# Last row of a pipelined attention kernel: the two halves of the heads change places

## The diff under test

In row 63, the last, `nth` and `nth_block` turn half 0 into half 1 and the other way round on all engines, from the turning of q to the stores. The first block of scores keeps its bank, so the banks change places too. TensorE's fixed order changes in four places: row 62's second `pv_product` goes ahead of row 63's second `scores`; row 63's first `pv_product` no longer stands between the output products of row 62, and both follow them, half 1 first; the output product of row 63 goes through its quarters in the opposite order. On VectorE the split of row 63's first y stands after the residual of row 62's second half. The order of the calls in the slots of ScalarE, POOL and SyncE stays.

```diff
         def s_bank(b, e):
-            return Y_BANK[e - 2] if not again(b) and e >= 2 else S_BANK[e]
+            return Y_BANK[e - 2] if not again(b) and e >= 2 else S_BANK[nth_block(b, e)]
...
+        def nth(b, n):
+            return 1 - n if last(b) else n
+
+        def nth_block(b, e):
+            return (e + 2) % 4 if last(b) else e
...
             def scores(b, p):
                 if live(b):
+                    second, p = p == 1, nth(b, p)
                     pe.wait_ge(qt_ready[p], b + 1)
                     pe.wait_ge(kt_ready, b + 1)
-                    if p == 1:
+                    if second:
                         pe.wait_ge(q_times_table[0], b + 1)
                     for j in range(PER_KV):
                         e = 2 * p + j // 2
                         if again(b) and j % 2 == 0:
-                            pe.wait_ge(exp_done[e], b)
+                            pe.wait_ge(exp_done[nth_block(b, e)], b)
...
             def out_product(b, n, half):
...
-                    if half == 0:
+                    ends = (0, KC - 1)
+                    if last(b):
+                        n, half = 1 - n, 1 - half
+                        ends = (KC // 2, KC // 2 - 1)
+                        pe.wait_ge(y_ready[half], b + 1)
+                    if not last(b) and half == 0:
                         pe.wait_ge(y_ready[0], b + 1)
-                    if half == 1 or n == 1:
+                    if not last(b) and (half == 1 or n == 1):
                         pe.wait_ge(y_ready[1], b + 1)
...
                 out_product(i - 3, 0, 1)
                 out_product(i - 3, 1, 0)
-                pv_product(i - 2, 0, parity)
+                if not last(i - 2):
+                    pv_product(i - 2, 0, parity)
                 ckv_product(i)
                 out_product(i - 3, 1, 1)
                 scores(i - 1, 0)
                 q_product(i, 1)
                 kv_product(i)
+                if last(i - 1):
+                    pv_product(i - 2, 1, parity)
                 scores(i - 1, 1)
-                pv_product(i - 2, 1, parity)
+                if not last(i - 1):
+                    pv_product(i - 2, 1, parity)
+                if last(i - 2):
+                    pv_product(i - 2, 0, parity)
...
             def exps(b, e):
                 if live(b):
+                    e = nth_block(b, e)
                     p = e // 2
                     act.wait_ge(max_ready[e], b + 1)
                     if again(b):
...
             def turn_q(b, n):
                 if live(b):
+                    second, n = n == 1, nth(b, n)
                     dve.wait_ge(q_done[n], b + 1)
-                    if n == 0:
+                    if not second:
                         dve.wait_ge(k_squared, b + 1)
                         if again(b):
                             dve.wait_ge(q_squared[1], b)
                     else:
-                        dve.wait_ge(q_added[0], b + 1)
-                        dve.wait_ge(q_squared[0], b + 1)
+                        dve.wait_ge(q_added[1 - n], b + 1)
+                        dve.wait_ge(q_squared[1 - n], b + 1)
...
                 maxima(i - 1, 1)
                 add_residual(i - 3, 1)
+                if last(i - 2):
+                    split_y_lo(i - 2, 0)
                 invert(i - 1, 0)
...
-                split_y_lo(i - 1, 0)
+                if not last(i - 1):
+                    split_y_lo(i - 1, 0)
```

More of the change, by code:

```diff
@@ L280, in spread_q @@
                 if live(b):
-                    if n == 1:
-                        sp.wait_ge(qt_ready[0], b + 1)
+                    second, n = n == 1, nth(b, n)
+                    if second:
+                        sp.wait_ge(qt_ready[1 - n], b + 1)
                     elif again(b):
@@ L291, in spread_p @@
                 if live(b):
+                    p = nth(b, p)
                     sp.wait_ge(p_squared[p], b + 1)
@@ L303, in store @@
                 if live(b):
+                    n = nth(b, n)
                     sp.wait_ge(out_added[n], b + 1)
@@ L489, in out_product @@
                                        lambda m, c: wo[:, m, c, n * N2:(n + 1) * N2],
-                                       range(4 * half, 4 * half + 4), (0, KC - 1))
-                    if half == 1:
+                                       range(4 * half, 4 * half + 4), ends)
+                    if ends[1] == 4 * half + 3:
                         mm.then_inc(out_done[n], 1)
@@ L810, in square_q @@
                 if live(b):
+                    second, n = n == 1, nth(b, n)
                     dve.wait_ge(q_added[n], b + 1)
-                    if n == 1:
-                        dve.wait_ge(qt_loaded[0], 64 * (b + 1))
+                    if second:
+                        dve.wait_ge(qt_loaded[1 - n], 64 * (b + 1))
                     elif again(b):
@@ L833, in square_p @@
                 if live(b):
+                    second, p = p == 1, nth(b, p)
                     dve.wait_ge(probs_ready[2 * p], b + 1)
                     dve.wait_ge(probs_ready[2 * p + 1], b + 1)
-                    if p == 1:
-                        dve.wait_ge(pt_loaded[0], 64 * (b + 1))
+                    if second:
+                        dve.wait_ge(pt_loaded[1 - p], 64 * (b + 1))
                     elif again(b):
```

## The program it belongs to

```python
proj = cond @ W_ada.T + b_ada                       # scale and shift of each row
h = layernorm(x) * (1 + scale) + shift
q = h @ Wq.T                                        # 16 heads of 64
c = h @ Wkd.T                                       # 256 latent channels
k, v = c @ Wku.T, c @ Wvu.T                         # 4 heads of 64
q, k = rope(q), rope(k)                             # x*cos + rotate_half(x)*sin
attn = softmax(q @ k.T / 8)                         # 4 query heads share one k, v
out = x + (attn @ v) @ Wo.T
```

## Baseline

| | |
|---|---|
| time, median of 3 runs (lowest, highest) | 2095.69 us (2095.34, 2096.22) |
| the profiled execution's own time | 2094.81 us |
| its span in the trace | 2093.0 us |
| mean granted clock of TensorE, share of full speed | 0.993 |
| TensorE matmuls (PE) busy | 2044.3 us, 98% |
| VectorE (DVE) busy | 1362.3 us, 65% |
| GpSimd (POOL) busy | 962.9 us, 46% |
| ScalarE (ACT) busy | 839.6 us, 40% |
| chain of work that ended last | 94% PE, 1% each DMA, DVE, SPq, POOL, ACT |

### One profiled run, no edit

How to read it: one execution, slowest core, us unless ns; L and a number is a source line. 1 busy time by engine, 2 the same in 40 slices (tenths; PEclk the granted TensorE clock), 3 DMA queues, 4 the chain that set the end, 5 groups by cost and what they waited for, 6 DMA issues and landing times.

```text
span 2093.0 us, 33855 instructions
## 1 busy us (share of the span) xinstructions
PE 2044.3 (98%) x10184; PEld 1632.3 (78%) x10184; DVE 1362.3 (65%) x2458; ACT 839.6 (40%) x2837; POOL 962.9 (46%) x777
## 2 busy tenths in 40 slices
PE   6799999999999999999999999999999999999998
PEld 3678878888888888888888888887888888888875
DVE  5866656656656656656656656656666666666653
ACT  2444344344344344343343343343343343343341
POOL 0544444445445445445445445445445445445432
PEclk9999999999999999999999999999999999999999
DMA  9445445445445445445445445455445445445443
GB/s 380 117 115 139 114 124 138 114 124 138 113 125 138 113 125 138 112 126 138 112 127 138 111 127 138 111 128 138 111 128 136 112 128 133 115 129 133 105 109 91
DMA packets 308323, 271.80 MB, mean 130 GB/s; under 512 B 107856, under 2 KB 271824, under 8 KB 307280
## 3 DMA queue, kind: packets, MB, share of 16 engines
q1 hardware_dynamic: 308304, 271.58, 48.7%
HBM read 86.37 MB, written 34.08 MB: 58 GB/s over the span
## 4 chain that ended last, share of the span: by engine, by line
PE 94%; DMA 1%; DVE 1%; SPq 1%; POOL 1%; ACT 1%; issue 0%; DVEq 0%; ACTq 0%; POOLq 0%
PE bank_g L389 17%; PE bank_h L389 17%; PE bank_a L389 16%; PE bank_b L389 16%; PE bank_c L389 13%; PE bank_h L477 3%; PE bank_g L477 3%; PE bank_a L461 2%; PE bank_d L461 2%; PE bank_f L461 2%; PE bank_e L461 2%; SPq L240 1%; DMA ada_w<-in_w_ada 1%; DMA q_raw<-qsq 0%; POOL q_nat L1074 0%
## 5 line engine op out<-in xcount | busy, mean ns | idle before, releaser
L1074 POOL TENSOR_TENSOR q_nat<-q_nat,turned 128x512 f32<-128x512 f32 x128 | 206.8, 1615 | 635.8 <-DVE turned L768 635.8
L389 PE MATMUL bank_g<-wo,yt 128*128 128x512 f32 x1536 | 379.4, 396 | 0.0
L389 PE MATMUL bank_h<-wo,yt 128*128 128x512 f32 x1536 | 372.4, 392 | 0.0
L389 PEld LDWEIGHTS bank_g<-wo,yt 128*128 128x128 f32 x1536 | 283.5, 188 | 110.5 <-issue 51.9
L389 PE MATMUL bank_b<-wq,ht 128*128 128x512 f32 x1536 | 363.4, 392 | 3.4 <-DVE turned L768 3.4
L389 PE MATMUL bank_a<-wq,ht 128*128 128x512 f32 x1536 | 361.4, 390 | 1.8 <-ACT pb L613 1.8
L389 PEld LDWEIGHTS bank_a<-wq,ht 128*128 128x128 f32 x1536 | 289.3, 188 | 63.1 <-issue 2.6
L389 PEld LDWEIGHTS bank_b<-wq,ht 128*128 128x128 f32 x1536 | 285.4, 189 | 60.8 <-issue 3.7
L389 PEld LDWEIGHTS bank_h<-wo,yt 128*128 128x128 f32 x1536 | 284.3, 188 | 59.3 <-issue 1.6
L602 ACT ACTIVATE qt<-q_raw 128x512 fp32r<-128x512 f32 x128 | 144.6, 1130 | 443.1 <-DMA q_raw<-qsq 443.1
L1062 POOL TENSOR_TENSOR qt<-q_raw,qt 128x512 fp32r<-128x512 f32 x128 | 200.0, 1562 | 85.8 <-ACT qt L602 85.8
(11 more groups left out here) (101 smaller groups left out, 2910.7 us busy)
## 6 DMA issues: line engine op xcount, KB each, us to landing
xs<-in_x SPq DMA_DIRECT2D x64, 512.0 KB, 3.9
xt<-xsq SPq DMA_DIRECT2D x256, 128.0 KB, 2.8
q_raw<-qsq SPq DMA_DIRECT2D x512, 64.0 KB, 2.1
pa<-psq SPq DMA_DIRECT2D x256, 128.0 KB, 2.6
pb<-psq SPq DMA_DIRECT2D x256, 128.0 KB, 2.7
res<-in_x SPq DMA_DIRECT2D x64, 512.0 KB, 3.5
out_y<-res SPq DMA_DIRECT2D x128, 256.0 KB, 2.8
ada_w<-in_w_ada SPq DMA_DIRECT2D x8, 1024.0 KB, 11.7
```

Of the source, the lines that this page charges most:

```text
L389: mm = pe.matmul(bank_ap, stationary(s, k), moving(m, k), start=(k == n_k[0] and (s, m) == PASSES[0]), stop=(k == n_k[1] and (s, m) == PAS ...
L1074: pool.tensor_tensor(q_nat[:, :], q_nat[:, :], turned[:, :], ALU.add).then_inc(q_added[n], 1)
```

## Measured

The edit hardly moved the run time (+0.21%).

The kernel after takes 2099.62 us (median of 19 runs, 2098.05 to 2101.05), against 2095.34 us before (19 runs, 2093.38 to 2097.1): 4.28 us more, ratio 1.0021 with a 95% interval of 1.0015 to 1.0028. It is slower, by about 0.2%: the interval lies wholly above 1 and on both sides of 1.002, so the result doesn't tell "within 0.2%" from "more than 0.2% slower".

The account below looks back on a forecast made before the run. TensorE was taken to bound the kernel, though waiting for other engines in the last row. Terms: 6.5 - 2.0 - 1.0 = 3.5 us later, plus a few tenths if the clock stays low; 2099.6 us, range 2097.6 to 2102.0.

Parts of the forecast that it names:

- the sooner q: Last row: q's first-made half is turned some 5 us sooner, but POOL's order keeps the first scores where they are.
- the second scores of the last row: Row 63: exponentials wait for row 62's second pv_product, so the second scores start near 2064.4 us, 6.5 us later.
- Row 62's pv_product, moved ahead of the second scores: Last row on TensorE: the product no longer follows the second scores, which gives back 2.0 us.
- The end: Output products: one pv_product no longer parts them, a 2.18 us wait shrinks to about 0.9; about 1.0 us given back.
- A longer pause: Last row: the pause may keep TensorE's clock low into the output product, costing a few tenths of a us more.
- The way out that it named: Unfallen clock: product and scores win back some 2.5 us; with probabilities a microsecond sooner too, no slower, near 2095.8 us.

## Review

### Why the prediction was right

It forecast 2099.6 us, slower by about 4 us, and 2099.62 us was measured. The mechanism was right, and the direction with it; that the two times agree to 0.02 us is luck. The runs of the kernel after spread over 3 us, the forecast added 3.9 us to a start of 2095.69 us, and 4.28 us over 2095.34 us was measured. Of its chances, 0.50 for a time within 0.2% and 0.45 for a slower one, the interval of the ratio (1.0015 to 1.0028) leaves both. The main cause of the loss: in the last row the exponentials of the half that goes first now write `pb`, which row 62's second pv_product (its probabilities times v) still reads, so they wait for it. ScalarE's order holds the high part of the second half's q behind them, and the second scores need it: they start 13.61 us after the first scores instead of 6.66 us. With the two probability buffers exchanged in the last row, and nothing else, the stretch from that row's first scores to its last residual fell from 43.99 to 38.48 us (39.35 us before the change), and the time to 2094.51 us, ratio 0.9998 (0.9988 to 1.0008) to the kernel before.

Step by step:

- It said that the sooner q would not reach the first scores of the last row, because POOL makes its low part only behind the addition for the second half. The outcome was right, the reason not the one that decides. The first scores stood where they were, although the q that is made first was turned 5.35 us sooner, counted back from them. But with that low part made 6.5 us earlier on POOL the scores still stood in place, with no idle time ahead of them, behind TensorE's own output product; only the later transfers moved, by 1.2 us, and the stretch became 0.87 us shorter (43.12 us, time 2098.21 us). So POOL's order cost 0.87 us by way of the transfers, and nothing at the first scores.
- It put the second scores of the last row 6.5 us later. They came 6.95 us later by the trace, counted from the first scores (the trace after is 1.14 us late already there, and ahead of anything that the change touches). The transfer of the probabilities landed 0.3 us later than the prediction put it: its last of four took 2.95 us, not 2.7 us. ScalarE was idle for 8.57 us until that pv_product was done, and went from the first block of exponentials to the second half's q without a pause, as forecast. The Trainium skill, "TensorE: Matmul & The Clock Gate", section "Architectural detail: the array is 16× 32×32, not 1× 128×128", says that ScalarE's and VectorE's queues are strictly first in, first out. The trace agrees: the high part of that q started 4.02 us after the first issue of its transfers with the buffer free, and 10.95 us after it (2052.23 to 2063.18 us) with the change, though each of these transfers landed 2.1 us after its issue in both.
- Row 62's pv_product, moved ahead of the second scores, was to give back 2.0 us behind them. It gave 1.92 us: in the chain row 62's output starts 5.03 us later, the second scores 6.95 us.
- The end was to give back about 1.0 us. It gave 0.90 us: in the chain before, row 63's two pv_products and the pause before the second took 4.26 us; in the chain after, the two with the pauses before and behind them take 3.36 us. The wait for the residual fell from 2.18 to 0.87 us.
- A longer pause was to keep the clock low into the output product and cost a few tenths more. It cost about 0.4 us, in one execution of each kernel: row 62's output matmuls take 6.58 + 5.51 us in the chain, against 5.94 + 2.75 + 2.97 us before. What remains, 0.08 us, is in row 63's. Sum: 6.95 - 1.92 - 0.90 + 0.43 + 0.08 = 4.64 us.
- The way out that it named, a clock that doesn't fall in the broken pause, didn't come about: in the stretch of the late pv_product and the exponentials the granted clock was 0.50. The windows of the trace after (stretch, length, then busy time and count of TensorE's matmuls, its weight loads, VectorE, ScalarE and POOL, the clock, the share and rate of transfers):

```profile
2053.90:2059.70 5.80, 0.06 (x3) 0.01 (x2) 1.86 (x4) 0.00 (x0) 0.00 (x0) 0.80 0.67 168
2059.70:2065.90 6.20, 1.96 (x4) 0.28 (x4) 0.10 (x1) 3.90 (x17) 1.51 (x1) 0.50 0.25 88
2065.90:2068.90 3.00, 2.96 (x13) 2.96 (x14) 0.79 (x2) 0.54 (x3) 2.04 (x2) 0.50 0.00 0
2068.90:2075.40 6.50, 6.50 (x25) 5.22 (x25) 2.62 (x4) 2.86 (x15) 2.04 (x2) 0.84 0.36 83
2075.40:2084.30 8.90, 7.48 (x33) 4.78 (x31) 3.23 (x4) 1.10 (x2) 0.00 (x0) 1.00 0.40 118
```

TensorE was almost idle for 5.8 us and granted 0.50 (1.2 of 2.4 GHz) from the pv_product to the end of the second scores; the output product began at the lower level and came back to the higher. The Trainium skill's page "TensorE: Matmul & The Clock Gate", section "What's actually happening" of its part 1, puts it as "the default state is throttled, and activity releases the throttle"; the trace agrees with both levels, 0.50 and, from 2075.40 us on, 1.00.

The rival, that the place of the pv_product ahead of the scores is what costs, was refuted: with that place kept and the buffer free the loss was gone, and with the product put back as well the stretch became only 0.65 us shorter still. Moving the second q ahead of the exponentials on ScalarE alone gave back 1.9 of the 4.64 us (stretch 42.12 us, time 2097.24 us): the late exponentials then held up row 62's y through VectorE's order, for 2.25 us of TensorE, and the matmuls behind that pause ran slow. So the late exponentials are the cause. With the change as it is they act through ScalarE's order, and once that is relieved through VectorE's.

What stays open: whether the order with the buffers exchanged and the pv_product back behind the scores is truly faster than the kernel before. Its stretch is 1.52 us shorter (37.83 us) in one trace, its time 2093.56 us, ratio 0.9994 (0.9985 to 1.0004).

### What to carry to other kernels

When two halves change places, every buffer that they share with the row before changes its last reader too: look for which old reader each first write now meets. A wait at the head of an engine's fixed order costs whatever stands behind it, here a small piece of q that had landed some 7 us before; free the buffer first, since moving single pieces around the wait only lets the next queue show it. And a sooner start of one stage is worth nothing until the chain of waits shows that the stages behind it would be free to take it.

### What the runs showed of the hardware

A pause of the same length didn't always bring TensorE's clock down. Behind the 2.18 us wait at the end of the kernel before, 24 output matmuls took 5.71 us in the chain, near the 5.51 us that they take undisturbed. Behind the 2.25 us wait in the run with q ahead of the exponentials, twelve took 4.61 us against 2.92 us, with a granted clock of 0.63 in that stretch and 1.00 in the pause itself:

```profile
2062.80:2065.80 3.00, 3.00 (x15) 2.17 (x13) 1.36 (x3) 2.10 (x13) 1.68 (x2) 1.00 0.01 3
2065.80:2068.07 2.27, 0.02 (x1) 0.00 (x0) 1.82 (x2) 2.22 (x11) 0.36 (x1) 1.00 0.00 0
2068.07:2072.70 4.63, 4.63 (x13) 3.67 (x14) 0.20 (x1) 0.00 (x0) 2.04 (x2) 0.63 0.51 117
```

That run's stretch was expected at 40.1 us and took 42.12 us; its expectation named neither the wait nor the slow matmuls behind it, 1.69 us longer than the twelve before.

Neither the length of a pause nor steady work ahead of it decides. All six kernels have the same wait of 1.78 or 1.79 us where row 63's q_product of half 0 waits for row 62's exponentials, behind 30 us of work with hardly a gap, at a granted clock of 1.00. In four traces (the kernel before, the change, the buffers exchanged alone, the low part first on POOL) the 24 matmuls behind it took 7.30 to 7.33 us, at a granted clock of 0.76 or 0.77; in the other two 5.68 us, at 1.00. Here is TensorE in the kernel before, then in the one with the buffers exchanged and the pv_product put back:

```profile
2031.84 7.30 PE L389 MATMUL bank_a<-wq,ht 128*128 128x512 f32 x24 [1.78 <-ACT pb L613]
```

```profile
2033.18 5.68 PE L401 MATMUL bank_a<-wq,ht 128*128 128x512 f32 x24 [1.78 <-ACT pb L636]
```

This wait lies ahead of the stretch that is compared above, so it doesn't touch these figures, but it is worth 1.6 us of a run's time. One trace of each kernel can't tell such a cost from chance, so whether the slow twelve matmuls belong to the order of that run or to that execution is open.
